# Three of sixteen experts multiplied before the loop in place of clock-keeping matmuls, with a third expert buffer

**Profiler page.** The page is one execution under the profiler, slowest core; times in us unless marked ns, Lnnn a source line. Parts: engine busy times, 40 slices in busy tenths (PEclk is TensorE's granted clock), DMA queues, the critical chain, the costliest instruction groups (busy, mean ns, idle before and its releaser), DMA issues.

```text
span 438.1 us, 10664 instructions; the slowest of 8 cores (433.9 to 438.1 us)
## 1 busy us (share of the span) xinstructions
PE 413.5 (94%) x4165; PEld 356.8 (81%) x4165; DVE 312.6 (71%) x665; ACT 216.3 (49%) x473; POOL 122.9 (28%) x206
## 2 busy tenths in 40 slices
PE   7898989999999999999999999999988999999996
PEld 7786878888888978888888878888877878977785
DVE  4689477878778788878787787878662346998432
ACT  4433445646373637546373737455453453615450
POOL 6344033314133225314142334323110210710100
PEclk9999999999999999999999999999999999999999
DMA  7347665957568486665567574657473150200000
GB/s 179 95 108 196 170 198 128 218 142 204 168 162 226 121 206 137 160 199 140 167 157 201 129 219 105 147 149 190 144 189 126 27 191 1 97 1 1 0 1 19
DMA packets 48377, 59.34 MB, mean 135 GB/s; under 512 B 8952, under 2 KB 42952, under 8 KB 48328
## 3 DMA queue, kind: packets, MB, share of 16 engines
q1 hardware_dynamic: 47496, 58.03, 49.9%
q10 hardware_dynamic: 832, 0.63, 0.6%
HBM read 30.81 MB, written 0.20 MB: 71 GB/s over the span
## 4 chain that ended last, share of the span: by engine, by line
SPq 58%; PE 20%; DVE 9%; issue 6%; DMA 3%; ACT 3%; POOL 1%; DVEq 0%; ACTq 0%
SPq L365 25%; SPq L373 24%; PE psum L1460 2%; SPq L343 2%; DMA qstack<-qhi 2%; DMA e<-in_L_xattn_Wv 2%; PE psum L1408 2%; PE psum L1655 2%; PE psum L1426 2%; SPq L344 1%; PE psum L1720 1%; SPq L243 1%; PE psum L1700 1%; DVE marked L1182 1%; PE psum L1589 1%
## 5 line engine op out<-in xcount | busy, mean ns | idle before, releaser
L923 DVE TENSOR_REDUCE mx<-psum 100x4 f32<-100x1444 f32 (+1 forms) x72 | 106.6, 1490 | 18.6 <-PE psum L1387 18.5
L677 ACT ACTIVATE prob<-psum 120x800 f32<-120x800 f32 (+1 forms) x96 | 75.3, 844 | 28.1 <-PE psum L1408 28.1
L1408 PE MATMUL psum<-qstack,kstack 128*122 128x200 f32 x384 | 56.5, 284 | 2.8 <-DMA qstack<-qhi 1.6
L1408 PEld LDWEIGHTS psum<-qstack,kstack 128*122 128x122 f32 x384 | 48.5, 186 | 7.0 <-ACT prob L677 3.6
L1460 PE MATMUL psum<-e 128*128 128x256 f32 x208 | 50.6, 387 | 0.0
L1460 PEld LDWEIGHTS psum<-e 128*128 128x128 f32 x208 | 37.6, 190 | 6.1 <-issue 1.9
L1339 PE MATMUL psum<-wctx,cparts 128*122 128x256 f32 x240 | 40.4, 299 | 0.6 <-DVE cparts L226 0.4
L1426 PE MATMUL psum<-prob,v 120*32 120x100 f32 (+1 forms) x1536 | 36.5, 250 | 0.0
L523 POOL TENSOR_TENSOR qm<-qT,pairmask 128x400 f32<-128x400 f32 x16 | 13.9, 870 | 79.7 <-DVE qT L912 79.7
L1339 PE MATMUL psum<-cparts,wctx 128*128 128x362 f32 x160 | 33.8, 342 | 1.6 <-DVE klo L904 1.6
L1426 PEld LDWEIGHTS psum<-prob,v 120*32 120x32 f32 (+1 forms) x1536 | 33.0, 110 | 2.4 <-issue 0.5
(11 more groups left out here) (262 smaller groups left out, 745.8 us busy)
## 6 DMA issues: line engine op xcount, KB each, us to landing
kstack<-khi SPq DMA_DIRECT2D x128, 90.5 KB, 3.4
e<-in_w1T SPq DMA_DIRECT2D x16, 512.0 KB, 4.6
e<-in_w SPq DMA_DIRECT2D x16, 512.0 KB, 5.6
qstack<-qhi SPq DMA_DIRECT2D x128, 50.0 KB, 2.1
kstack<-klo SPq DMA_DIRECT2D x64, 90.5 KB, 3.0
ctx<-in_ctxT SPq DMA_DIRECT2D x15, 361.0 KB, 3.7
qstack<-qlo SPq DMA_DIRECT2D x64, 50.0 KB, 2.3
xs<-in_x SPq DMA_DIRECT2D x6, 200.0 KB
```

The source lines that it names most:

```text
L677: nc.scalar.activation(prob[0:MSIZE[mc], mc, 8 * h:8 * h + 8, :].rearrange("p (g j) s -> p g (j s)", g=2), psum[0:MSIZE[mc], 2 * h:2 * h + ...
L923: nc.vector.reduce_max(mx[:, 8 * c + 2 * q + a:8 * c + 2 * (q + heads):2], psum[0:S, q:q + heads, 0:M], AX.X).then_inc(quad_free, 1)
L1408: last = nc.tensor.matmul(bank(2 * h + q // 2, 4 * S, parts=MWIDE)[:, 2 * S * (q % 2):2 * S * (q % 2) + 2 * S], kstack[:, b % 2, h, q, chu ...
```

**Timings so far.**

| what | value |
| --- | --- |
| median of 2 runs | 443.39 us (442.95 to 443.82) |
| the profiled execution's own time | 439.86 us |
| its span, slowest core | 438.1 us (cores 433.9 to 438.1) |
| granted TensorE clock | 1.000 on six cores, 0.996 on two |
| TensorE matmul busy | 413.5 us (94%) |
| VectorE busy | 312.6 us (71%) |
| ScalarE busy | 216.3 us (49%) |
| GpSimd busy | 122.9 us (28%) |
| DMA | 59.34 MB, mean 135 GB/s |

**Computes.**

```python
# layer 0, for 16 batches of x (100 x 256) and context (361 x 192)
q = x @ Wq + bq; k = y @ Wk + bk; v = y @ Wv + bv        # 16 heads of 16
attn = softmax(q k^T / 4); out = attn @ v
x = x + tanh(g) * (relu(out @ W1 + b1) @ W2 + b2)
# layer 0 ffn: queries normalised over the whole batch, top-k keys, 256 experts of one row
# layer 1: cross attention, 8 heads of 64, and then
def _L1_ffn_ref(x, w1, w2):                 # w1 (16, 256, 512), w2 (16, 512, 256) as laid out
    mid = jnp.einsum('amh,ehn->aemn', x, w1)
    out = jnp.einsum('aemn,enh->amh', mid, w2)
# that is out = x @ sum over e of (w1[e] @ w2[e]), there is nothing non-linear between them
```

**Patch.**

- Experts 0 to 2 are multiplied before the loop, in 24 single matmuls (`early_product`) summed in bank 7; they take the place of 38 `keep_warm` matmuls. VectorE copies the sum to `prod` once.
- The loop multiplies 10 experts in place of 13; steps 1, 4, 6, 9 and 11 have none (`LIGHT`). The three last stay after the loop.
- In the step ahead of a light one (but for step 1) the first scores, and their maxima, that the light step would begin with are moved to before the gram matmuls.
- There are three expert buffers in place of two. Experts 0 and 1 are loaded ahead of context 3 and of all the stacks, and expert 2 once the staged weights in its buffer have been used.
- Two semaphores of the layer norms are shared, and a scratch for DMA descriptors is set to 1024 bytes. The stacks are still copied from SBUF to SBUF.

```diff
-        e1 = sb("e1", [128, 2, 4, D]); e2 = sb("e2", [128, 2, 4, D])
+        e1 = sb("e1", [128, SLOTS, 4, D]); e2 = sb("e2", [128, SLOTS, 4, D])
...
-        HOSTS = [b for b in range(B) if b not in (0, 6, 11)]
-        LATE = range(len(HOSTS), B)
+        EARLY = 3
+        LIGHT = (1, 4, 6, 9, 11)
+        HOSTS = [b for b in STEPS if b not in LIGHT]
+        LATE = range(EARLY + len(HOSTS), B)
+        LOAD_AT = {EARLY + i: b for i, b in enumerate((1, 2, 3, 5, 6, 8, 10, 11, 12, 13, 14, 15))}
...
                 def load_experts(e):
-                    if 2 <= e < LATE[-1]:
-                        bk, n = ring("prod1", HOSTS[e - 2])
-                        sp.wait_ge(ring_full[bk], n + 1)
-                    sp.dma_start(e1[:, e % 2], w1T[e]).then_inc(e_loaded[e % 2], 16)
-                    sp.dma_start(e2[:, e % 2], w2[e]).then_inc(e_loaded[e % 2], 16)
+                    if e >= SLOTS:
+                        if e - SLOTS < EARLY:
+                            sp.wait_ge(gram_full, 1)
+                        else:
+                            bk, n = ring("prod1", host(e - SLOTS))
+                            sp.wait_ge(ring_full[bk], n + 1)
+                    sp.dma_start(e1[:, e % SLOTS], w1T[e]).then_inc(e_loaded[e % SLOTS], 16)
+                    sp.dma_start(e2[:, e % SLOTS], w2[e]).then_inc(e_loaded[e % SLOTS], 16)
...
+                load_experts(0)
+                load_experts(1)
                 next_context(3)
+                sp.wait_ge(wparts_ready, 5)
+                load_experts(2)
                 load_query_stacks(0)
...
-                load_experts(0)
...
-                sp.wait_ge(wparts_ready, 5)
-                load_experts(1)
...
-                sp.wait_ge(late_full, 1)
                 load_experts(LATE[-1])
...
+                dve.wait_ge(gram_full, 1)
+                nc.vector.tensor_copy(prod[:], bank(7, 2, D)).then_inc(gram_added, 1)
                 for b in STEPS:
-                    if peak:
+                    if peak and (b == 1 or b not in LIGHT):
                         maxima(b + 1, 0)
...
+                    if b + 1 in LIGHT:
+                        maxima(b + 2, 0)
...
+                early_slices = ((mo, e, k) for mo in range(2) for e in range(EARLY) for k in range(4))
+
+                def early_product(n):
+
+                    for mo, e, k in itertools.islice(early_slices, n):
+                        if mo == 0 and k == 0:
+                            pe.wait_ge(e_loaded[e], 32)
+                        last = nc.tensor.matmul(bank(7, 2, D)[:, mo, :], e1[:, e, k, 128 * mo:128 * mo + 128], e2[:, e, k, :],
+                                                start=e == 0 and k == 0, stop=e == EARLY - 1 and k == 3)
+                        if (mo, e, k) == (1, EARLY - 1, 3):
+                            last.then_inc(gram_full, 1)
...
                 scores(0, 3)
-                keep_warm(3)
+                early_product(2)
                 transpose_x(2)
-                keep_warm(3)
+                early_product(2)
                 queries(2)
                 scores(1, 0)
-                keep_warm(8)
+                early_product(5)
                 values_of(2, 0)
                 pe.wait_ge(selected, 7)
                 put_parts(0)
+                early_product(2)
                 scores(1, 1)
...
                 scores(1, 3)
-                keep_warm(8)
+                early_product(5)
                 tscores(0, 0)
                 put_parts(1)
-                keep_warm(4)
+                early_product(3)
                 tscores(0, 1)
-                keep_warm(4)
+                early_product(2)
                 tscores(0, 2)
-                keep_warm(4)
+                early_product(3)
...
-                    if peak:
+                    if peak and (b == 1 or b not in LIGHT):
                         scores(b + 1, 0)
...
                     if finish:
                         pe.wait_ge(o_free, t + 1)
+                        if t == 0:
+                            pe.wait_ge(gram_added, 1)
...
+                    if b + 1 in LIGHT:
+                        scores(b + 2, 0)
                     if finish and b < B - 1:
                         pe.wait_ge(xlo_ready, t + 1)
                         open_tail("gram")
```

More of the change, by code:

```diff
@@ L12 @@
+import itertools
 from contextlib import ExitStack
@@ L36 @@
 TOP, NKEY, NEXP = 4, 32, 256
+SLOTS = 3
 EPS = 1e-5
@@ L112, in program @@
         wlate = sb("wlate", [128, 2, HID])
-        first_loaded = sem("first_loaded"); loaded = sem("loaded"); x_loaded = sem("x_loaded"); ctx_loaded = sem("ctx_loaded"); e_loaded = [sem(f"e_loaded{i}") for i in range(2)]
+        first_loaded = sem("first_loaded"); loaded = sem("loaded"); x_loaded = sem("x_loaded"); ctx_loaded = sem("ctx_loaded"); e_loaded = [sem(f"e_loaded{i}") for i in range(SLOTS)]
         late_loaded = sem("late_loaded"); bo1_loaded = sem("bo1_loaded"); pair_loaded = sem("pair_loaded"); own_loaded = sem("own_loaded"); mlp_loaded = sem("mlp_loaded"); second_loaded = sem("second_loaded")
@@ L145, in program, with host, expert @@
         TAIL[B - 1] = ["nat", "oT", "x2T", "qf"]
+        STEPS = range(1, B)
         def stages(b):
             return [0 <= b + i < B for i in (0, 1, 2, 3, -1)]
-        HOSTS = [b for b in range(B) if b not in (0, 6, 11)]
-        LATE = range(len(HOSTS), B)
+        EARLY = 3
[3 more added lines that the diff above has]
+        LOAD_AT = {EARLY + i: b for i, b in enumerate((1, 2, 3, 5, 6, 8, 10, 11, 12, 13, 14, 15))}
+        def host(e):
+            return HOSTS[e - EARLY]
+        def expert(b):
+            return EARLY + HOSTS.index(b)
         ring_uses = []
@@ L183, in tail @@
             return sum(len(TAIL[u]) for u in range(t)) + TAIL[t].index(name)
-        STEPS = range(1, B)
         OWN = [(i, kind, n) for i in range(NB) for kind, count in (("K", 4), ("V", 3)) for n in range(count)]
@@ L227, in split_mix @@
                                            ALU.add).then_inc(mix, 1)
-        wstage = e1[:, 1].rearrange("p a n -> p (a n)").rearrange("p (k n) -> p k n", k=2)
+        wstage = e1[:, SLOTS - 1].rearrange("p a n -> p (a n)").rearrange("p (k n) -> p k n", k=2)
         FIRST, LATER = slice(0, 512), [KEY1, VAL1]
@@ L305, in program @@
         f_full = [sem(f"f_full{i}") for i in range(NB)]; f_free = [sem(f"f_free{i}") for i in range(NB)]
-        ln3_stat = sem("ln3_stat"); ln3_var = sem("ln3_var"); ln3_eps = sem("ln3_eps"); ln3_rstd = sem("ln3_rstd"); xl3_ready = sem("xl3_ready")
-        ln4_stat = sem("ln4_stat"); ln4_var = sem("ln4_var"); ln4_eps = sem("ln4_eps"); ln4_rstd = sem("ln4_rstd"); xl4_ready = sem("xl4_ready")
+        ln3_var = sem("ln3_var"); ln3_rstd = sem("ln3_rstd"); xl3_ready = sem("xl3_ready")
+        ln4_var = sem("ln4_var"); ln4_eps = sem("ln4_eps"); ln4_rstd = sem("ln4_rstd"); xl4_ready = sem("xl4_ready")
         biased3 = sem("biased3"); rden1_ready = sem("rden1_ready")
@@ L408, in _ @@
                         load_query_stacks(b + 1)
-                    if b in HOSTS and HOSTS.index(b) + 2 < B:
-                        load_experts(HOSTS.index(b) + 2)
+                    for e in LOAD_AT:
+                        if LOAD_AT[e] == b:
+                            load_experts(e)
                     if b == 1:
@@ L588, in root @@
                     nc.gpsimd.tensor_tensor(vare[:, k, :], mv[:, k, 1:2], eps[:], ALU.add).then_inc(eps_added, 1)
-                    pool.wait_ge(eps_added, m + 1)
+                    pool.wait_ge(eps_added, B + m + 1)
                     nc.gpsimd.tensor_tensor(rstd[:, k, :], vare[:, k, :], half[0:S, :], ALU.pow).then_inc(ready, 1)
@@ L609, in _ @@
                 for m in range(NB):
-                    root(m, 0, ln3_var, ln3_eps, ln3_rstd)
+                    root(m, 0, ln3_var, ln1_eps, ln3_rstd)
                     pool.wait_ge(xl3_ready, m + 1)
@@ L942, in add_product @@
                     dve.wait_ge(ring_full[bk], n + 1)
[L943 to L946, removed]
+                    nc.vector.tensor_tensor(prod[:, i, :], bank(bk, D), prod[:, i, :], ALU.add).then_inc(ring_free[bk], 1)
                 nc.vector.memset(wctx[64:128, 3, :].bitcast(F32), 0.0).then_inc(wparts_ready, 1)
@@ L1082, in norm3 @@
                     nc.vector.bn_stats(stat[:, k, :], xs[:, m, :]).then_inc(stat_sem, 1)
-                    dve.wait_ge(stat_sem, m + 1)
+                    dve.wait_ge(stat_sem, B + m + 1)
                     carry(5 + 4 * (k + 2 * m))
@@ L1093, in then @@
                     dve.wait_ge(bn_step, done[0])
-                dve.wait_ge(gram_full, 1)
+                dve.wait_ge(gram_full, 2)
                 nc.vector.tensor_tensor(gram[:], bank(0, 2, D), gram[:], ALU.add).then_inc(gram_added, 1)
@@ L1240, in after_ffn @@
                     dve.wait_ge(f_free[m], f3("y2") + 1)
-                    norm3(m, 0, ln3_stat, ln3_var)
+                    norm3(m, 0, ln1_stat, ln3_var)
                 def centre(m):
```

(18 more changed lines are left out.)

**Effect.** The kernel now needs 2.4% more time.

The changed kernel is slower: 453.3 us (median of 11 runs) against 441.85 us for the kernel before (10 runs), a ratio of 1.0239 with a 95% interval of 1.0208 to 1.0271. The medians are over all runs; each ratio uses the fast runs alone and leaves out the few in which some cores ran at a lower clock, so it differs a little from the quotient of the medians.

What follows compares the result with a forecast made beforehand. TensorE, busy for 94% of the span, was taken as the bound. Light steps -6.3 us, scores moved ahead -1.7 and the start +1.5 gave some 6.5 us less, 436.9 us; the prediction was 436.8 us, range 432.5 to 441.0.

Steps and rivals of the forecast that it cites:

- The step that failed: In the loop, expert loads were said to keep a step or more of lead, so no waits for them were expected.
- TensorE's 94% busy: Where the change acts, TensorE was said to bound the kernel, busy for 94% of the span.
- The slower outcome: At the start, late slices or transposed scores would lose 10 us or more, for 447 us; chance of slower 0.04.
- Moving the first scores of a light step to the step before it: In four light steps, half of the 0.88 us wait for VectorE's reduction goes, 0.4 us each: 1.7 us less.
- The light steps: In the loop, three more steps without an expert return 2.1 us each, not 3.9: 6.3 us less.
- The start: Ahead of the loop, 24 slices (11.7 us) replace 38 warming matmuls (about 9 us); waits swallow about one: 1.5 us more.

**Why the prediction was wrong.**

The forecast was 436.8 us, with a range of 432.5 to 441.0; the kernel took 453.3 us and is 2.4% slower. The forecast started from the 443.39 us of two runs and took off 6.5 us, 1.5%; ten runs of the kernel before have a median of 441.85 us.

**The step that failed: the expert loads were said to keep a step or more of lead, so that no wait for them was expected in the loop.** No time of SyncE's queue stood behind that sentence. The queue issues 24 stack copies for a batch at about 0.63 us each, and with a context and an expert one round takes 18.35 us. The kernel before issues an expert behind such a round too, but 17 us ahead of its product (issued at 76.08, multiplied from 93.16). The changed kernel issues experts 3 and 4 only one step ahead. On the slowest core expert 3 was issued at 71.9 us and wanted at 70.4, and its data came at 81. TensorE waited 10.7 us there, 6.5 to 9.7 on the others, and ran at the lower clock for some us behind it (2.4 us lost on the slowest). This is the main cause of the slower time: with only experts 3 and 4 issued ahead of the stack copies, the ratio to the kernel before went from 1.0239 to 0.9967, about 12 us. With expert 3 alone moved, expert 4 was 5.3 to 8.1 us late in its place and the kernel took 451.9 us. Experts 5 and later are also issued behind stack copies, but two steps ahead, and were never late. So one step of lead was too little behind a round that is as long as a step; whether a shorter round would have mended it as well was not tried. The page of the kernel before warned of the queue, and the forecast did not use it: on its slowest core the chain that ended last had 58% of the span on SyncE's queue and 20% on TensorE, while the forecast took TensorE's 94% busy as the whole answer.

**Where the danger was looked for.** The slower outcome was given a chance of 4%, through data late ahead of the loop, because experts 0 and 1 are loaded ahead of the contexts and stacks. That did not come: the first attention product started at 49.0 to 52.9 us on the eight cores of the changed kernel (median 50.2) and at 47.8 to 49.7 us in the kernel before (median 49.1). An expert was late one step further on.

**Moving the first scores of a light step to the step before it: forecast -1.7 us, and the sign was wrong.** The maxima started 1.1 us earlier against the attention product, less than the scores did, because VectorE was held by the split of the context, which waits for ScalarE. The maxima, 1.65 us, then stood ahead of the gram addition that frees TensorE's bank for the next transposes, and pushed it back by 1.0 us. A wait of 0.88 us became one of 1.41 us, in four light steps. At full clock a pair of steps (a full one and the light one behind it) lasted 39.4 us as changed, 38.56 us with VectorE's two operations exchanged, and 38.56 us with nothing moved: the move costs 0.8 us a pair, 3.3 us in four. Even with the operations exchanged it returns nothing, since the light step is 0.54 us shorter and the full step ahead, which now holds the scores, 0.53 us longer. Exchanging the two operations took about 5.8 us off the whole kernel by the ratios (8.2 by the medians), which is more than 3.3 us; the clock, too, no longer fell behind those waits.

**The light steps: forecast 2.1 us each, and that was right.** With the loads early and nothing moved ahead, steps 4 and 9 last 18.24 and 18.25 us where they had 20.3 and 20.3 to 20.5. Step 1 gave a little more, 2.5 us on seven cores (20.06 to 17.53). On core 0 of the kernel before it gave 3.7 us (21.24 to 17.53), as a wait of 1.05 us for ScalarE that this core alone had also went.

**The start: forecast +1.5 us, measured +1.2 between the medians of the eight cores.** The working counts 38 warming matmuls as about 9 us; the diff takes out 34 (3 + 3 + 8 + 8 + 4 + 4 + 4), which at 0.26 us each are 8.8 us. With that number the term would have been +1.9 us, so the slip did not matter.

**The clock was not in the sum at all.** The kernel before holds 1.00 through the loop. In the changed one the granted clock is down to 0.50, or within 0.02 of it, in parts of 70 to 90 us on every core, behind the long wait, and falls again for 3 to 10 us behind one or two of the four 1.41 us waits on seven cores of eight. Density of matmuls is not the reason: with the loads early the clock is 1.00 from 70 to 90 us, and with the 1.41 us waits gone it is 1.00 from 90 us to the end of the loop on all cores. The Trainium skill, "TensorE: Matmul & The Clock Gate", section "What's actually happening", says that "the default state is throttled, and activity releases the throttle". The trace agrees for the long wait, behind which the clock fell on all eight cores; of the 32 waits of 1.41 us it fell behind nine.

**What is left when both faults are mended.** With the loads early and VectorE's operations exchanged the kernel took 439.2 us (ratio 0.9974, 0.9941 to 1.0007), and with early loads and nothing moved ahead 437.1 us (0.9912, 0.9871 to 0.9953). So once the loads are in time the idea is worth about 0.9% in the kernel's time. That 437.1 us lies near the forecast of 436.8 us is in part luck: the forecast started 1.5 us too high and held 1.7 us for a move that this kernel does not make. The forecast's two other terms, the light steps and the start, add up to 4.8 us, and the cores on which TensorE never waits for the stacks of batch 15 show about that much: the two in the last of these runs have spans of 429.3 and 429.9 us, the seven of the kernel before 433.9 to 436.8 us. The kernel's time is that of the slowest core, and there the queue is the next limit: on the slowest cores of these two runs TensorE waits 4.0 and 3.1 us for the query stacks of batch 15. In the first of them the queue of that core pauses for nobody between 50 and 330 us, while a core that did not meet this wait ended at 429.1 us. What decides which cores meet it was not tried. Nor was a kernel that issues the loads from another engine's queue, nor one that keeps two steps of lead for experts 3 and 4 in another way. The Trainium skill, "DMA: Bandwidth & Descriptors", section "Issuing engines are not separate DMA queues", says that several issuing engines only save the sequencer's time to initiate a DMA, "which is usually small relative to the DMA itself". Here it is not small: one copy takes 0.63 us to issue and 2 to 3 us to land, and 24 of them fill 15 us of a step of 17.5 to 20.3 us.

**What to carry to other kernels.**

Before a step is made shorter, add up the issue time of every DMA that each queue must send in that step, and set it beside the new length of the step; a queue that just keeps up with the old step is the next bound, and the chain that ended last can name it, whatever the busy shares say. Lead is measured in the queue's time, not in loop steps: a load that must be there at the start of the next step goes ahead of bulk copies, or is issued a step earlier behind them. When work is moved earlier on one engine, look at what holds its consumer, and at what it now delays there.

**What the runs showed of the hardware that was not expected.**

- Behind a wait of only 1.41 us, on a TensorE that was busy for 92% of the span, the granted clock at times fell to 0.50 (1.2 GHz), and with these waits gone it did not fall. On core 3 of the changed kernel it fell behind two of four such waits; step 9 lasted 22.8 us there and 18.5 us on core 7, where it fell behind none of them. In the kernel before, waits of 1.05 and 1.6 us on core 0 had no such effect. Why the same wait lowers the clock on one core and not on another was not found.
- A copy from SBUF to SBUF takes SyncE about 0.63 us to issue, whether it moves 50 or 90 KB (0.58 or 0.59 us, and the gap behind it, for both kinds on core 3 of the changed kernel).
